# Image stage of a vision-language block: four image buffers, images loaded first, token sums before the transpose, normalization in three passes

### Which function is being tuned?

```python
def proj(img, W, b):
    return jnp.einsum('bnf,of->bno', _patchify(img), W) + b
main = proj(x, W_main, b_main)                       # 64 features
xl = proj(_shift2d(x, 0, -SHIFT), W_sx, b_sx)        # 16 each
xr = proj(_shift2d(x, 0, SHIFT), W_sx, b_sx)
yu = proj(_shift2d(x, -SHIFT, 0), W_sy, b_sy)
yd = proj(_shift2d(x, SHIFT, 0), W_sy, b_sy)
tok = jnp.concatenate([main, xl, xr, yu, yd], axis=-1)
h = (tok - mu) * rsqrt(var + EPS) * ln_g + ln_b
h = jnp.concatenate([h, txt], axis=1)
h = h + attn(layernorm(h))       # 8 heads of 64
h = h + ffn(layernorm(h))        # shared expert + 3 of 16 experts per row
```

### What does the change do?

Four octet buffers for the images instead of two; the first four loads are issued by ACT's queue at once, the other four by SP's queue in between text and rows. The images lie octet by octet in HBM. The text is loaded in two halves, the wait for the second one standing before octet 4's statistics. The shifted features are added to the features by one matmul into the same PSUM bank (`shifted`), ACT adds the bias on the way out, and the tokens are four transposes. DVE takes the statistics straight from PSUM and makes (token - mean) * gain in one instruction for each pair of images, ACT multiplies by the inverse root, POOL adds the shift. The token tiles move to the space of `xs_all`, the staged attention weights to that of `kt`. The splitting of the attention weights, on DVE, now stands before the first octet instead of behind the second. All rows go out by SP's queue, and the loops are unrolled.

```diff
@@ sync
-            for i in range(2):
-                sp.dma_start(ximg[i][:, :, :], x[:, :, i * OI:(i + 1) * OI]).then_inc(S[f"x_in{i}"], 16)
-            sp.dma_start(tbias[:, :], tok_bias.partition_broadcast(128)).then_inc(S["tok_in"], 16)
+            sp.dma_start(tb_col[:, :], tok_bias).then_inc(S["tok_in"], 16)
             sp.dma_start(tgb[:, :, :], tok_gb.partition_broadcast(128)).then_inc(S["tok_in"], 16)
-            sp.dma_start(h[IMG:T, :, :], txt).then_inc(S["txt_in"], 16)
...
-            with sp.Fori(1, NOCT // 2) as j:
-                for i in range(2):
-
-                    sp.wait_ge(S["z_done"], j * 2 + i - 1)
-                    sp.dma_start(ximg[i][:, :, :], x[:, :, bass.ds(j * (2 * OI) + i * OI, OI)]).then_inc(S[f"x_in{i}"], 16)
+
+            def text_in(first, name):
+                half_b = slice(first, first + B // 2)
+                for p, q in ((0, 64), (64, TXT)):
+                    sp.dma_start(h[IMG + p:IMG + q, half_b, :], txt[p:q, half_b, :]).then_inc(S[name], 16)
+
+            text_in(0, "txt_in")
+            for o in range(XB, XB + 2):
+                image_in(sp, o)
+            text_in(B // 2, "txt_in2")
             sp.dma_start(w_sh[:, :], w_ffn[0]).then_inc(S["ffn_in"], 16)
-            for i in range(2):
-                image_rows(sp, NOCT - 2 + i, i)
+            image_rows(sp, 0, 0)
+            image_in(sp, XB + 2)
+            image_rows(sp, 1, 1)
+            image_in(sp, XB + 3)
+            for o in range(2, NOCT):
+                image_rows(sp, o, o % 2)
@@ gpsimd
-                after(pool, "tok_mul", o)
-                nc.gpsimd.tensor_tensor(tnorm[i][0:PAIR, :, :], tpre[i][0:PAIR, :, :],
-                                        tgb[0:PAIR, 0:1, :].to_broadcast([PAIR, NPAIR, D]), ALU.mult).then_inc(S["tok_g"], 1)
-                after(pool, "tok_g", o)
-                nc.gpsimd.tensor_tensor(tnorm[i][0:PAIR, :, :], tnorm[i][0:PAIR, :, :],
-                                        tgb[0:PAIR, 1:2, :].to_broadcast([PAIR, NPAIR, D]), ALU.add).then_inc(S["tok_norm"], 1)
...
+            for o in range(NOCT):
+                patch_scale(o, o % 2)
+                if o >= 1:
+                    patch_shift(o - 1, (o - 1) % 2)
+                if o >= 3:
                     first_rs(o - 3)
@@ tensor
-            def tokens(o, i):
-
-                after(pe, "z_copied", o)
-                after(pe, "tok_biased", o, -1)
+            def shifted(o):
+
+                after(pe, "zs_copied", o)
+                nc.tensor.matmul(bank[o % 4][:, 0:OI], s1[:, :], zs[o % 2][:, :], start=False, stop=True,
+                                 skip_group_check=True).then_inc(S["zsum_done"], 1)
+
+            def tokens(o):
+
+                after(pe, "zm_copied", o)
+                after(pe, "tok_g", o, -1)
                 for t in range(NPAIR):
-                    sl = slice(t * PAIR, (t + 1) * PAIR)
-                    nc.tensor.matmul(bank[3 + i][0:PAIR, t * D:(t + 1) * D], zm[i][:, sl], ident[:, :], start=True, stop=False)
-                    m = nc.tensor.matmul(bank[3 + i][0:PAIR, t * D:(t + 1) * D], zs[i][:, sl], s1[:, :], start=False, stop=True)
+                    m = nc.tensor.transpose(bank[4 + o % 2][0:PAIR, t * D:(t + 1) * D], zm[o % 2][:, t * PAIR:(t + 1) * PAIR], ident[:, :])
                 m.then_inc(S["tok_done"], 1)
@@ scalar
+            for o in range(XB):
+                image_in(act, o)
             act.wait_ge(S["zs_zero"], 2)
...
+            def biased(o):
+
+                after(act, "zsum_done", o)
+                after(act, "tok_done", o, -1)
+                nc.scalar.activation(zm[o % 2][:, :], bank[o % 4][:, 0:OI], ACT.Identity, bias=tb_col[:, 0:1]).then_inc(S["zm_copied"], 1)
+
+            def scaled(o):
+
+                i = o % 2
+                after(act, "tok_g", o)
+                after(act, "tok_rs", o)
+                for t in range(NPAIR):
+                    m = nc.scalar.activation(tpre[i][0:PAIR, t, :], tpre[i][0:PAIR, t, :], ACT.Copy, scale=trs[i][0:PAIR, t:t + 1])
+                m.then_inc(S["tok_mul"], 1)
@@ vector
-            def norm(o, i):
+            def centred(o):
+
+                i, tok = o % 2, bank[4 + o % 2]
                 after(dve, "tok_done", o)
-                after(dve, "tok_g", o, -1)
-                tp = tpre[i][0:PAIR, :, :]
-                nc.vector.tensor_tensor(tp, bank[3 + i][0:PAIR, :].rearrange("p (t d) -> p t d", d=D),
-                                        tbias[0:PAIR, :].unsqueeze(1).to_broadcast([PAIR, NPAIR, D]), ALU.add).then_inc(S["tok_biased"], 1)
...
                 after(dve, "tok_mv", o)
-                nc.vector.tensor_tensor(tp, tp, tmv[0:PAIR, :, 0:1].to_broadcast([PAIR, NPAIR, D]), ALU.subtract).then_inc(S["tok_sub"], 1)
-                if ok(o - 2):
-                    first_stats(o - 2, i)
-                after(dve, "tok_sub", o)
-                after(dve, "tok_rs", o)
-                nc.vector.tensor_tensor(tp, tp, trs[0:PAIR, :].unsqueeze(2).to_broadcast([PAIR, NPAIR, D]), ALU.mult).then_inc(S["tok_mul"], 1)
-
-            for i in range(2):
-                norm(i, i)
+                after(dve, "tok_norm", o, -1)
+                for t in range(NPAIR):
+                    m = nc.vector.scalar_tensor_tensor(tpre[i][0:PAIR, t, :], tok[0:PAIR, t * D:(t + 1) * D], tmv[i][0:PAIR, t, 0:1],
+                                                       tgb[0:PAIR, 0, :], ALU.subtract, ALU.mult)
+                m.then_inc(S["tok_g"], 1)
 
             dve.wait_ge(S["attn_in"], 96)
             nc.vector.tensor_copy(wqkv[:, 0, :], wqkv_stage).then_inc(S["w_split"], 1)
...
-            with dve.Fori(2, NOCT // 2) as j:
-                for i in range(2):
-                    norm(j * 2 + i, i)
+            for o in range(NOCT):
+                centred(o)
+                if o == 2:
+                    dve.wait_ge(S["txt_in"], 32)
+                if o >= 2:
+                    first_stats(o - 2, o % 2)
@@ arrays
-        "x": img.transpose(6, 4, 7, 3, 1, 0, 2, 5).reshape(128, NKC, B * IMG),
+        "x": img.transpose(6, 4, 7, 3, 1, 0, 2, 5).reshape(128, NKC, NOCT, OI).transpose(2, 0, 1, 3),
```

More of the change, by code:

```diff
@@ L37 @@
 OI = OCT * IMG
+XB = 4
 PAIR = 2 * IMG
@@ L110, in over_x2t @@
             return x2t[:, at:at + n * k].rearrange("p (n k) -> p n k", n=n)
-        ximg = [over_x2t(i * NKC * OI, NKC, OI) for i in range(2)]
+        ximg = [over_x2t(i * NKC * OI, NKC, OI) for i in range(XB)]
         z_all = sb("z_all", [128, 4, OI])
@@ L115, in build @@
         zs = [z_all[:, 2 + i, :] for i in range(2)]
-        tpre = [over_x2t(2 * NKC * OI + i * NPAIR * D, NPAIR, D) for i in range(2)]
-        tnorm = [over_x2t(2 * NKC * OI + (2 + i) * NPAIR * D, NPAIR, D) for i in range(2)]
+        xs_all = sb("xs_all", [128, RT * 2 * ROW + 2 * NTILE])
+        over_xs = [xs_all[:, i * NPAIR * D:(i + 1) * NPAIR * D].rearrange("p (t d) -> p t d", t=NPAIR) for i in range(4)]
+        tpre, tnorm = over_xs[0:2], over_xs[2:4]
+        tb_col = sb("tb_col", [128, 1])
         tstat = sb("tstat", [128, NPAIR, 6])
-        tmv = sb("tmv", [128, NPAIR, 2])
-        trs = sb("trs", [128, NPAIR])
+        tmv = [sb(f"tmv{i}", [128, NPAIR, 2]) for i in range(2)]
+        tve = [sb(f"tve{i}", [128, NPAIR]) for i in range(2)]
+        trs = [sb(f"trs{i}", [128, NPAIR]) for i in range(2)]
         st1, st2 = sb("st1", [128, OCT, 6]), sb("st2", [128, 2, 6])
@@ L131, in build @@
         kt = [sb(f"kt{i}", [128, NC, GT]) for i in range(2)]
-        xs_all = sb("xs_all", [128, RT * 2 * ROW + 2 * NTILE])
         vf = [sb(f"vf{i}", [128, H, DH + 1]) for i in range(4)]
@@ L157, in build @@
         wo_stage = qt[1][:, :, :].rearrange("p c t -> p (c t)")[:, 0:NC * D]
-        wqkv_stage = over_x2t(2 * NKC * OI + 4 * NPAIR * D, 1, 3 * H * DH).rearrange("p a n -> p (a n)")
+        wqkv_stage = kt[0][:, :, :].rearrange("p c t -> p (c t)")[:, 0:3 * H * DH]
         def over_wz(at, *shape):
@@ L215, in build @@
         for name in (
-            "x_in0 x_in1 wz_in tok_in attn_in ffn_in txt_in img_in0 img_in1 out_done "
+            "x_in0 x_in1 x_in2 x_in3 wz_in tok_in attn_in ffn_in txt_in txt_in2 img_in0 img_in1 out_done "
             "rows_set pt_zero wz_zero zs_zero ones_set id_zero id_set s1_zero s1_set iota_set iota_f "
-            "z_done z_copied tok_done tok_biased tok_stat tok_mv tok_ve tok_rs tok_sub tok_mul tok_g tok_norm "
+            "z_done zs_copied zsum_done zm_copied tok_done tok_stat tok_mv tok_ve tok_rs tok_g tok_mul tok_norm "
             "st1_raw st1_done mean1_done ve1_done rs1_done xn_ready xt_done xt_copied qa_done qb_done q_copied k_copied "
@@ L444, in first_rs, with patch_scale @@
                 nc.gpsimd.tensor_tensor(rs1[0:T, bass.ds(o * OCT, OCT)], ve1[0:T, :], half[0:T, :], ALU.pow).then_inc(S["rs1_done"], 1)
-            def patch_tail(o, i):
-                after_all(pool, ("ones_set", 5), ("tok_mv", o, 1))
```

(125 more changed lines are left out.)

2 lines of the change are left out of this document (removed).

### Where does the old version spend its time?

One profiled execution on the slowest core, in us unless ns is written; L12 is line 12 of the kernel. 1 busy time (PEld: TensorE's weight loads), 2 busy tenths in 40 slices (PEclk: granted clock), 3 DMA queues, 4 the chain that ended last, 5 costly groups with the idle time before them and its releaser, 6 DMA issues.

```text
span 971.3 us, 21625 instructions
## 1 busy us (share of the span) xinstructions
PE 703.8 (72%) x6192; PEld 578.9 (60%) x6192; DVE 599.2 (62%) x1659; ACT 440.4 (45%) x1027; POOL 676.2 (70%) x782
## 2 busy tenths in 40 slices
PE   3472599987988879888797788589887777877000
PEld 2362377876777768767676677458665655655000
DVE  1197578777887987888778786534333333333095
ACT  2121388666766757666666665214333223332000
POOL 2169354687887887878778777755777777777553
PEclk9686699888998998999899886589999999999555
DMA  7540000000000000000000000157666565663196
GB/s 197 163 136 19 12 1 2 18 26 19 22 27 17 24 27 19 25 19 24 24 19 24 20 24 28 34 169 216 197 185 175 176 184 166 176 182 118 49 349 214
DMA packets 71473, 85.60 MB, mean 88 GB/s; under 512 B 13943, under 2 KB 65152, under 8 KB 71355
## 3 DMA queue, kind: packets, MB, share of 16 engines
q1 hardware_dynamic: 33912, 37.34, 13.5%
q10 hardware_dynamic: 24976, 25.32, 9.4%
q0 software_dynamic: 12544, 22.44, 6.9%
HBM read 55.50 MB, written 31.85 MB: 90 GB/s over the span
## 4 chain that ended last, share of the span: by engine, by line
issue 26%; POOL 24%; PE 18%; DMA 8%; DVE 8%; ACT 1%; POOLq 1%; DVEq 0%; SPq 0%
POOL dispatched L533 8%; POOL expert_rows L546 7%; POOL s L488 6%; DMA expert_rows<-yb,xs_all 5%; PE bank L603 4%; PE bank L687 3%; DMA x2t<-expert_rows 3%; PE bank L735 2%; PE bank L650 2%; PE bank L703 2%; POOL h L494 2%; POOL rs L500 1%; DVE h L1255 1%; PE bank L783 1%; ACT p L884 1%
## 5 line engine op out<-in xcount | busy, mean ns | idle before, releaser
L546 POOL DMA_INDIRECT expert_rows<-yb,xs_all x200 | 194.4, 972 | 73.2 <-issue 51.8
L533 POOL DMA_INDIRECT dispatched<-pay,sloti x192 | 198.3, 1033 | 62.0 <-issue 58.4
L488 POOL TENSOR_TENSOR s<-s,mx 113x904 bf16<-113x904 bf16 x64 | 109.3, 1708 | 45.0 <-DVE mx L1142 44.4
L1243 DVE TENSOR_TENSOR yb<-bank,xs_all 128x256 f32<-128x256 f32 x100 | 42.3, 423 | 142.8 <-DMA expert_rows<-yb,xs_all 140.8
L603 PE MATMUL bank<-xt,wqkv 128*128 128x452 f32 x384 | 114.4, 434 | 1.2 <-DVE xt L1155 0.7
L783 PE MATMUL bank<-xe,kt 128*128 128x256 f32 x400 | 105.3, 386 | 0.1
L921 ACT ACTIVATE xe<-bank 128x256 f32<-128x256 f32 x100 | 38.3, 383 | 140.2 <-PE bank L771 132.9
L792 PE MATMUL bank<-kt,hide 128*128 128x128 f32 x400 | 67.2, 291 | 47.6 <-DVE hide L1233 47.0
L792 PEld LDWEIGHTS bank<-kt,hide 128*128 128x128 f32 x400 | 55.3, 191 | 73.8 <-DVE hide L1233 60.9
L884 ACT ACTIVATE p<-s 113x904 bf16<-113x904 bf16 x64 | 61.3, 957 | 53.8 <-POOL s L488 53.5
L603 PEld LDWEIGHTS bank<-xt,wqkv 128*128 128x128 f32 x384 | 77.5, 220 | 7.3 <-DVE xt L1155 0.9
(11 more groups left out here) (161 smaller groups left out, 1799.4 us busy)
## 6 DMA issues: line engine op xcount, KB each, us to landing
kt<-in_w_ffn ACTq DMA_DIRECT2D x100, 192.0 KB
xs_all<-dispatched SPq DMA_DIRECT2D x100, 130.0 KB, 2.5
x2t<-expert_rows SPq DMA_DIRECT2D x16, 672.0 KB
x2t<-in_x SPq DMA_DIRECT2D x8, 864.0 KB, 5.6
out_h<-h ACTq DMA_DIRECT2D x16, 224.0 KB
expert_rows<-yb,xs_all POOLq DMA_INDIRECT x200, 2.3
dispatched<-pay,sloti POOLq DMA_INDIRECT x192, 2.3
h<-in_txt SPq DMA_DIRECT2D x1, 2464.0 KB
```

The source lines that it names most:

```text
L488: nc.gpsimd.tensor_tensor(s16[k % 2][0:T, :, :], s16[k % 2][0:T, :, :], mx[k % 2][0:T, :].unsqueeze(2).to_broadcast([T, H, T]), ALU.subtra ...
L533: pool.indirect_dma_start(out=xs_dram[:, :], out_offset=bass.IndirectOffsetOnAxis(ap=sloti[:, b // GRP, b % GRP, c:c + 1], axis=0), in_=pa ...
L546: pool.indirect_dma_start(out=y_dram[:, :], out_offset=bass.IndirectOffsetOnAxis(ap=xs[slot][:, j, ROW - 1:ROW].bitcast(I32), axis=0), in_ ...
```

### What were the times without the change?

| what | value |
|---|---|
| median time | 970.14 us |
| profiled execution: its time, its span | 973.1 us, 971.3 us |
| PE, DVE, ACT, POOL busy | 72%, 62%, 45%, 70% |
| PE's granted clock, mean over the span | 0.865 |
| one octet's image load | 864.0 KB, x8 |
| text | 2464.0 KB |
| attention weights wq, wkv, wo | 256.0, 512.0, 256.0 KB |
| one half of an octet's rows into `h` | 72.0 KB, x16 |
| other loads of the stage: bo, tgb, tbias, w_sh, wz in all, gw and eb | 64.0, 128.0, 64.0, 192.0, 240.0, 16.0 KB |

### What did the forecast say?

The image stage was taken as bound first by loads, then by POOL. Start 15, octets 4 and tail 3.5 made 22 to 23 us, counted as 25 with larger packets: 970 - 25 = 945 us, 8 times in 10 between 936 and 956.

### What happened to the run time?

Change in run time: -2.3%.

The changed kernel takes 948.78 us (median of 4 runs, 946.21 to 952.06) against 970.56 us of the kernel before on the same chip; the ratio is 0.9767, with a 95% interval of 0.9742 to 0.9791. The profiled execution took 947.45 us, with a span of 945.5 us and a mean granted clock of 0.882.

The account below looks back on a forecast made before the run.

Parts of the forecast that it names:

- the start: Ahead of the first octet's layer-norm statistics on DVE: they start at about 42 us instead of 57.29, saving 15.
- the tail: From the last of the five octets' statistics to the first xn: 12.45 us loses about 3.5.
- the longer pieces: Image loads in larger packets: loads in a few microseconds sooner, so 25 counted instead of 22 to 23.
- The five octets: Five octets from the first statistics on: 5.7 us each instead of 6.5, saving 4 of 32.36 us.
- The way to the other side: Image stage loads: first rows land only after 65 us, gain gone, lower clock at attention, 976 us; slower given 0.03.

### Why was the prediction right, and where its sum was off?

The main cause of the measured 21.8 us is that the image stage ends and the attention steps (the first `xn`) start 24.5 us earlier, at 77.59 us instead of 102.10, with 868 to 869 us behind them either way. Two parts of the change carry most of it. With the old order of the loads alone put back (the images from the third on behind text and weights again, all on SP's queue) the kernel takes 960.78 us, 12.0 more; with the gain multiplication alone put back on POOL it takes 956.29 us, 7.5 more; with both put back 967.97 us, 19.2 of the 21.8.

The prediction named both: loads and norm, once done one after the other, overlap, and POOL loses a pass in each octet. It gave 945 us and 936 to 956; the time is 948.78. The mechanism was right. That the sum came so close is in part luck: the start gave 4.3 us more than its term, the tail 2.3 us less, and the longer pieces, for which 2 to 3 us were counted on top, gave 1.0. The three terms, one by one:

**The start of the first statistics was undersized: 19.3 us instead of 15.** The step was to divide all bytes ahead of the first rows, 9.6 MB, by 233 GB/s, the rate of one stretch of the kernel before, which gave a start at 42 us. The rate was too low. In the kernel before the text comes in one load of 77 rows. In the changed kernel it is cut into loads of 64 and 13 rows, and the queues move 381 GB/s between 25 and 30 us; with loads of 77 rows again it is 258 GB/s there. The last load ahead of the rows, `w_sh`, is issued at 23.92 us in the changed kernel and lands at 37 us; with the text in 77 rows it is issued at 22.91 us and lands at 43 us, and the first statistics start at 44.08 us, close to the 42 that the prediction had. Estimated from these landings, the 9.6 MB came in at some 260 and 224 GB/s.

The load of `w_sh`, in the changed kernel and with the text in 77 rows (the last number is the time from issue to landing):

```profile
w_sh<-in_w_ffn SPq DMA_DIRECT2D x1, 192.0 KB, 13.1
```

```profile
w_sh<-in_w_ffn SPq DMA_DIRECT2D x1, 192.0 KB, 20.0
```

The wait was another one, too: the prediction had the first rows wait behind the loads, but in the changed kernel the loads no longer hold them. They leave at 34.34 us, and DVE, busy with the third octet until 36.61, waits only 1.37 us for them; the statistics start 3.65 us after the rows leave, just as with the old order put back, where the queues moved nothing between 40 and 45 us and the rows left at 45.70. By the trace, what sets the start there is the pace of PE, an octet each 3.83 us. PE begins only at 13.66 us instead of 10.40, because it waits for the weights `wz`, small loads on SP's queue that come in beside four image loads on ACT's queue; with all images behind them on SP's queue it begins at 9.81 us. The layout of the images, from which the prediction hoped for a few microseconds more, gave 1.5 at the first statistics and 1.0 at the first `xn`.

From the waits of the kernel after (us in total, times, longest):

```profile
PE bank L581 <- DMA wz<-in_w_sy: 13.7, 1, 13.7
```

The Trainium skill, page "DMA: Bandwidth & Descriptors", section "Why a DMA increments its semaphore by 16 and not by 1", has a rule that fits: a load runs on the largest number of engines, up to 16, that divides the slowest dimension on both of its sides, which is 11 for 77 rows and 16 for 64. The traces agree as far as the 381 and 258 GB/s go; how many engines a load used they do not show.

**The five octets came out as predicted, 28.3 us against 28.5, by two errors that cancel.** The pace of 5.7 us an octet allowed for a loop (DVE's aggregation waits for POOL's inverse roots, POOL's next octet for DVE), but too generously: undisturbed octets take 4.9 to 5.5 us. The prediction also named one of DVE's passes wrongly: the subtraction of 0.98 us stays, with the gain in it (1.12 us an octet), and what leaves DVE beside the bias pass is the multiplication by the inverse root (0.69 us). One octet takes 7.67 us, because image 6 comes late: its load stands in SP's program behind the first rows, which wait until 34.34 us for the norm, so that it is issued at 36.31 us. PE, whose program has image 6 ahead of octet 4's tokens, waits 4.5 us for it and then runs its 12 matmuls in 4.77 us instead of 3.07, at a granted clock of 0.78 between 40 and 45 us; DVE then waits 2.4 us for octet 4.

From the timeline of the kernel after:

```profile
34.34 1.92 SPq L327 DMA_DIRECT2D h<-xs_all  x2
36.31 0.51 SPq L321 DMA_DIRECT2D x2t<-in_x  x1
...
42.94 4.77 PE L581 MATMUL bank<-x2t,wz 128*128 128x288 f32 x12 [4.50 <-DMA x2t<-in_x]
```

That is also why the text in 77-row loads costs 6.1 us at the first statistics but 3.6 at the first `xn`: DVE is so late then that it no longer waits behind image 6, and the five octets take 25.80 us. By that, the late image 6 costs about 2.5 us in the changed kernel.

**The tail was oversized: 1.2 us instead of 3.5.** The prediction took off a pass of POOL and DVE's last multiplication. In the kernel before these two took 1.26 and 0.69 us there, some 2 us together, so the 3.5 was too much by its own working. And DVE's multiplication did not set the end: it was through at 92.94 us, while POOL was busy with an inverse root until 93.01. Behind the last statistics the tail is POOL's program alone: the shift of the last octet but one, the inverse root, the shift of the last octet, the next inverse root, and the clearing of `pay` (2.70 us). Against the kernel before, the gain pass and one inverse root of the tokens (1.03 us) are gone from it, but a second shift of 1.26 us has come in, because POOL now shifts each octet one octet later. So one pass fell out on balance, and with the gain put back on POOL, twice in this tail, it took 13.94 us, longer than the 12.45 before the change.

From the timeline of the kernel after:

```profile
66.65 1.26 POOL L473 TENSOR_TENSOR xs_all<-xs_all,tgb 72x512 f32<-72x512 f32 x1
...
68.21 1.67 POOL L458 TENSOR_TENSOR rs<-ve,half 113x8 f32<-113x8 f32 x1
69.84 1.26 POOL L473 TENSOR_TENSOR xs_all<-xs_all,tgb 72x512 f32<-72x512 f32 x1
...
71.40 1.67 POOL L458 TENSOR_TENSOR rs<-ve,half 113x8 f32<-113x8 f32 x1
```

The way to the other side, queues that move too little and hold DVE behind the text until 65 us, did not come: the queues moved 412 GB/s between 5 and 10 us. With 22 to 23 us from the terms and 25 counted, the 24.5 at the first `xn` lie between; that the median moved by 21.8 is within the spread of the runs (946 to 952 us).

What stays open is what neither the order nor the gain pass explains. With both put back the median is still 2 to 3 us below the kernel before, and the first `xn` 5.4 us earlier (96.73 against 102.10). By the trace this lies ahead of the first statistics (50.70 against 57.29): image 2 reaches PE at 32.65 us instead of 37.59, although it stands behind text and weights on one queue again. That kernel still has the text in loads of 64 and 13 rows and the images' new layout; what each of them gives there was not tried. Image 2 in that kernel, then in the kernel before:

```profile
32.65 4.74 PE L586 MATMUL bank<-x2t,wz 128*128 128x288 f32 x12 [13.38 <-DMA x2t<-in_x]
```

```profile
37.59 4.75 PE L571 MATMUL bank<-x2t,wz 128*128 128x288 f32 x12 [17.20 <-DMA x2t<-in_x]
```

How the other parts of the norm (the bias in ACT's copy, the inverse root on ACT, the shifted sum ahead of the transposes) share in the gain is open too: they were not tried one by one, and neither was an earlier load of image 6.

### What carries over to other kernels?

Idle time of an engine inside a closed loop is not slack: a pass of 1.26 us put back on POOL, which waited 0.57 us in each octet, lengthened the octet by 1.35 us (5.12 to 6.47) and left POOL's wait as it was, so follow the waits around the loop before counting on an engine's gaps. A load that shares a queue with stores should be issued ahead of a store that waits for late work: image 6, behind the first rows, went out at 36.31 us, and PE waited 4.5 us for it. And order alone is not enough where a buffer is missing: in the kernel before, the text moved behind two more images won 9.2 us and gave 4.8 back at the next image.

### What did the runs show of the hardware?

In these runs the rate of the loads hung on the shape of the text loads more than on the number of queues or on the length of the pieces. The changed kernel moved 381 GB/s between 25 and 30 us where the same loads with 77-row text moved 258. A second queue is not needed for such a rate: ACT's four image loads, issued by 2.2 us and landed at most 10.4 us after their issue, were long in by then, and with all loads on SP's queue and the text in 64 and 13 rows it moved 420 GB/s between 30 and 35 us. With image pieces of 1152 bytes instead of 6912 the changed kernel's first statistics moved by only 1.5 us. The stretch on one queue:

```profile
30.00:35.00 5.00, 2.76 (x6) 2.04 (x7) 3.65 (x4) 0.00 (x0) 0.00 (x0) 0.50 1.02 420
```

DVE and POOL took turns where both read two tiles. In the kernel before, DVE split the attention weights (the weights less their rounded half, `wo_r` and then `wqkv`) while POOL worked on tokens. DVE's two subtractions took 1.64 and 2.82 us there, against 0.69 and 1.75 in the changed kernel, where POOL is idle meanwhile; POOL's gain pass took 2.25 us and its shift 1.59, against their usual 1.26. The ends fit turns: counted back from its end by its undisturbed time, each of DVE's subtractions and POOL's shift begins within 0.15 us of the end of the other engine's instruction before it. Timeline of the kernel before, then of the kernel after:

```profile
49.06 2.25 POOL L455 TENSOR_TENSOR x2t<-x2t,tgb 72x512 f32<-72x512 f32 x1 [0.87 <-DVE x2t L988]
...
50.22 1.64 DVE L997 TENSOR_TENSOR wo_r<-qt,wo_r 128x512 fp32r<-128x512 f32 x1
...
51.40 1.59 POOL L458 TENSOR_TENSOR x2t<-x2t,tgb 72x512 f32<-72x512 f32 x1
...
51.79 2.82 DVE L998 TENSOR_TENSOR wqkv<-x2t,wqkv 128x1536 fp32r<-128x1536 f32 x1
```

```profile
21.15 0.69 DVE L1023 TENSOR_TENSOR wo_r<-qt,wo_r 128x512 fp32r<-128x512 f32 x1
21.76 1.75 DVE L1024 TENSOR_TENSOR wqkv<-kt,wqkv 128x1536 fp32r<-128x1536 f32 x1
```

The Trainium skill, page "SBUF — State Buffer", section "Who interferes with whom", says that a DVE instruction with two inputs in SBUF contends with a GpSimd instruction that reads SBUF, and that the order of issue decides which of them blocks. The trace agrees: DVE's subtraction that began at 50.22 us, while a POOL pass begun at 49.06 was running, ended only at 51.86, 0.55 us behind the end of that pass (51.31).
